# Frequency positions regrouped: the step with the two edge positions holds two pairs, the last step three

### Which function is being tuned?

```python
xh = jnp.fft.rfft2(x, axes=(1, 2), norm='ortho').reshape(B, H, Wf, 8, 96)
o1r = relu(xr @ w1[0] - xi @ w1[1] + b1[0])      # per block of 96 channels
o1i = relu(xi @ w1[0] + xr @ w1[1] + b1[1])
o2r = o1r @ w2[0] - o1i @ w2[1] + b2[0]
o2i = o1i @ w2[0] + o1r @ w2[1] + b2[1]
y = softshrink(o2r, 0.01) + 1j * softshrink(o2i, 0.01)
x = jnp.fft.irfft2(y, s=(H, W), axes=(1, 2), norm='ortho') + x
...
# layer 3: real values only
Xh = (f.real - f.imag)[:, :, :Wf]                # f = fft2(x)
spec = softshrink(relu(Xk @ w1[0] + b1[0]) @ w2[0] + b2[0], 0.01)
x = ifft2(spec).real + x
```

### Which lines change?

The grouping of the positions is changed: the step with the two edges now has halves of 2 positions (256 columns; the edges at slots 0 and 2, a plain position beside each), seven plain steps have halves of 4, and the last step holds five positions, 320 columns in each half. There are still 9 steps and the same number of columns in a layer. The edge step now treats its plain positions beside its edges on VectorE, GpSimd and ScalarE. The inverse has one tile of transposes more (26 for 25), and its later banks are in another order. The diff, with blank-line and comment context cut:

```diff
 SLOTS = KW + 1
-GROUPS = [(p, 4) for p in range(2, KW, 8)]
+GROUPS = [(p, min(4, (KW - p + 1) // 2)) for p in range(4, KW, 8)]
 EDGES = len(GROUPS) // 2
-GROUPS[EDGES:EDGES] = [(0, 1)]
+GROUPS[EDGES:EDGES] = [(0, 2)]
 COLS = [min(2 * n, KW - p) * HALF for p, n in GROUPS]
 LAG = [n * P - cols for (_, n), cols in zip(GROUPS, COLS)]
 N_G = len(GROUPS)
 def slots_b(g):
-    return 0 if g == EDGES else 1 + 4 * (g - (g > EDGES))
+    return 0 if g == EDGES else 2 + 4 * (g - (g > EDGES))
+def t_slot(k):
+    return {1: 2, 2: 1}.get(k, k)
 def b_tile(j):
 PLAIN = [g for g in range(N_G) if g != EDGES]
-T_TILES = [(g, t) for g in PLAIN for t in range(2)] + [(EDGES, 0)] + [(g, 2) for g in PLAIN[-1:] + PLAIN[:-1]]
+T_TILES = [(g, t) for g in PLAIN for t in range(2)] + [(EDGES, 0), (EDGES, 1)] + [(g, 2) for g in PLAIN[-1:] + PLAIN[:-1]]
 T_EDGE = T_TILES.index((EDGES, 0))
 T_BANKS = (0, 1, 2, 7, 3, 4, 5)
 N_TT = len(T_TILES)
+C_BANKS = (6, 3, 4, 5)
+C_BEHIND = [max([T_EDGE + 1] + [q for q in range(N_TT) if q != T_EDGE and T_BANKS[t_place(q) % len(T_BANKS)] == b])
+            for b in C_BANKS]
 T_FREED = [max([n + 1 for n in range(N_TILE - MLP_BANKS, N_TILE) if 8 - MLP_BANKS + n % MLP_BANKS == b] + [1]) for b in T_BANKS]
-
-
-def plain_tiles(s):
-    return sum(tiles(b) for b in range(s) if b % N_G != EDGES)
 def chunk_rows(k):
             return bank[:, 6 if q == T_EDGE else T_BANKS[t_place(q) % len(T_BANKS)], :]
         def c_bank(j):
-            return bank[:, (6, 7, 3, 4)[j % 4], :]
+            return bank[:, C_BANKS[j % 4], :]
         def d_banks(k):
             return [bank[:, 2 * (k % 3) + t, :] for t in range(2)]
             im, at = NSUM - 2 + p, t * n
             if q == T_EDGE:
                 last = copy(ZT[:, :, 0:2], t_bank(q)[:, 0:2 * CB].rearrange("p (s c) -> p c s", c=CB))
+            elif g == EDGES:
+                part = t_bank(q)[:, 0:2 * P].rearrange("p (s c) -> p c s", c=P)
+                copy(ZT[:, 0:P - CB, KW:KW + 2], part[:, CB:P])
+                copy(ZT[:, P - CB:CB, KW:KW + 2], t_bank(q)[:, 2 * P:3 * P].rearrange("p (s c) -> p c s", c=NB))
+                last = copy(ZT[:, :, 2:4], part[:, 0:CB])
             elif t < 2:
                 m = min(n, KW - p - at)
                 part = t_bank(q).rearrange("p (s c) -> p c s", c=P)[:, :, 0:m]
                 copy(ZT[:, 0:P - CB, im + at:im + at + m], part[:, CB:P])
                 last = copy(ZT[:, :, p + at:p + at + m], part[:, 0:CB])
             else:
-                part = t_bank(q).rearrange("p (s h c) -> p c h s", h=2, c=NB)
+                part = t_bank(q)[:, 0:n * P].rearrange("p (s h c) -> p c h s", h=2, c=NB)
                 if p + 2 * n <= KW:
                     last = copy(ZT[:, P - CB:CB, im:im + 2 * n].rearrange("p c (h s) -> p c h s", h=2), part)
                 else:
                 pool.wait_ge(mix_done, u * N_TILE + first_tile(s + 1))
                 pool.tensor_tensor(mark[:, s:s + 1], const[0:1, 0:1], const[0:1, 0:1], ALU.add)
                 q = prm[s // N_G % 2]
-                col_a = 8 if g == EDGES else 6
-                v = both(g)
-                last = pool.tensor_scalar(v, v, q[:, col_a:col_a + 1], None, ALU.add)
-                if g != EDGES:
-                    v = part_b(g)
-                    last = pool.tensor_scalar(v, v, q[:, 7:8], None, ALU.add)
+                parts = [(both(g), 6), (part_b(g), 7)]
+                if g == EDGES:
+                    parts = [(SA[:, 0:3:2, :], 8), (SA[:, 1:4:2, :], 6), (SB[:, 1, :], 7)]
+                for v, col in parts:
+                    last = pool.tensor_scalar(v, v, q[:, col:col + 1], None, ALU.add)
                 last.then_inc(bias_added, 1)
             def take_difference(u, i):
                     for i in range(min(n, KW - p - n) if t == 1 else n):
                         o = b_bank(j)[:, i * P:(i + 1) * P]
                         if t < 2:
-                            last = mm(o, T[:, p + t * n + i, 0:P], mat["dft_h"], start=True, stop=True)
+                            last = mm(o, T[:, t_slot(p + t * n + i), 0:P], mat["dft_h"], start=True, stop=True)
                         else:
-                            mm(o[0:NB], T[:, p + i, P:], mat["dft_h"], start=True, stop=True)
-                            last = mm(o[NB:P], T[:, min(p + n, KW - n) + i, P:], mat["dft_h"], start=True, stop=True)
+                            mm(o[0:NB], T[:, t_slot(p + i), P:], mat["dft_h"], start=True, stop=True)
+                            last = mm(o[NB:P], T[:, t_slot(min(p + n, KW - n) + i), P:], mat["dft_h"], start=True, stop=True)
                     last.then_inc(b_done, 1)
             def quad(o, r, c, m, col, v, start=False, stop=False):
                         pe.wait_ge(edge_done, (u + 1) * (NLAYER + 1))
                         pe.wait_ge(mlp_taken, (u + 1) * N_TILE)
                         for k, m in enumerate((mat["edge_lower"], mat["edge_upper"])):
-                            mm(o[:, k * CB:(k + 1) * CB], SA[:, k, :], mat["edge_a"], start=True, stop=False)
+                            mm(o[:, k * CB:(k + 1) * CB], SA[:, 2 * k, :], mat["edge_a"], start=True, stop=False)
                             last = mm(o[:, k * CB:(k + 1) * CB], SB[:, 0, :], m, start=False, stop=True)
                         last.then_inc(t_done, 1)
                         continue
                                    u * t_copies(N_TT - 1, t_engine(before)) + t_copies(before, t_engine(before)))
                     if t < 2:
                         pe.wait_ge(mlp_taken, u * N_TILE + first_tile(N_COMPLEX + g + 1))
-                    v = SB[:, slots_b(g):slots_b(g) + n, :] if t == 2 else SA[:, p + t * n:min(p + (t + 1) * n, KW), :]
-                    for i in range(v.shape[1]):
-                        last = pe.transpose(o[:, i * P:(i + 1) * P], v[:, i, :], mat["identity"])
+                    at, to = (slots_b(g), slots_b(g) + n) if t == 2 else (p + t * n, min(p + (t + 1) * n, KW))
+                    v = [(SB if t == 2 else SA)[:, i, :] for i in range(at, to)]
+                    if g == EDGES:
+                        v = [SA[:, 1, :], SA[:, 3, :], SB[:, 1, :]]
+                    for i in range(len(v)):
+                        last = pe.transpose(o[:, i * P:(i + 1) * P], v[i], mat["identity"])
                     last.then_inc(t_done, 1)
                 for j in range(N_C):
-                    needed = {0: T_EDGE, 1: T_EDGE + 2, 2: T_EDGE + 3, 3: T_EDGE + 4, (P - CB) // 4: N_TT - 1}.get(j)
+                    needed = {**dict(enumerate(C_BEHIND)), (P - CB) // 4: N_TT - 1}.get(j)
                     if needed is not None:
                         for e in range(2):
                             pe.wait_ge(t_taken[e], u * t_copies(N_TT - 1, e) + t_copies(needed, e))
             def add_re_bias(u, g):
                 act.wait_ge(diff_ready, u * N_G + (g + 1))
-                v, col = both(g)[0:CB], 4 if g == EDGES else 3
-                act.activation(v, v, ACT.Identity, bias=hprm[0:CB, col:col + 1]).then_inc(re_bias_added, 1)
+                parts = [(SA[0:CB, 0:3:2, :], 4), (SA[0:CB, 1:4:2, :], 3)] if g == EDGES else [(both(g)[0:CB], 3)]
+                for v, col in parts:
+                    last = act.activation(v, v, ACT.Identity, bias=hprm[0:CB, col:col + 1])
+                last.then_inc(re_bias_added, 1)
             def layers(u):
                 for s in range(N_STEP):
         @block.vector
         def _(dve):
-            def add_shrunk(u, s, n, t, v, q, hi, lo):
+            def add_shrunk(u, n, v, q, hi, lo):
                 rows = v.shape[0]
                 y = mlp_bank(n)[0:rows, 0:v.shape[1]]
                 dve.wait_ge(mlp_done, u * N_TILE + (n + 1))
                 dve.scalar_tensor_tensor(v, y, q[0:rows, hi:hi + 1], v, ALU.max, ALU.add).then_inc(upper_added, 1)
-                dve.wait_ge(upper_added, u * plain_tiles(N_STEP) + plain_tiles(s) + (t + 1))
+                dve.wait_ge(upper_added, u * N_TILE + (n + 1))
                 dve.scalar_tensor_tensor(v, y, q[0:rows, lo:lo + 1], v, ALU.min, ALU.add).then_inc(mlp_taken, 1)
             def add_edges(u, s, parts, factor):
                 n, e0 = first_tile(s), u * 2 * (NLAYER + 1) + 2 * (s // N_G)
+                plain = [SA[:, 1, :], SA[:, 3, :], SB[:, 1, :]]
                 for t, (rows, at, hi, lo) in enumerate(parts):
+                    v = plain[t][0:rows]
                     dve.wait_ge(mlp_done, u * N_TILE + (n + t + 1))
+                    dve.scalar_tensor_tensor(v, mlp_bank(n + t)[0:rows, P:2 * P], hi, v, ALU.max, ALU.add).then_inc(upper_added, 1)
                     last = dve.tensor_scalar(E[0:rows, at, :], mlp_bank(n + t)[0:rows, 0:P], hi, None, ALU.max)
                 last.then_inc(edge_step, 1)
+                dve.wait_ge(upper_added, u * N_TILE + (n + len(parts)))
                 dve.wait_ge(edge_step, e0 + 1)
                 for t, (rows, at, hi, lo) in enumerate(parts):
+                    v = plain[t][0:rows]
```

(13 more changed lines are left out.)

### What did one profiled run look like?

How to read it: one execution, slowest core, us unless ns; L and a number is a source line. 1 busy time by engine, 2 the same in 40 slices (tenths; PEclk the granted TensorE clock), 3 DMA queues, 4 the chain that set the end, 5 groups by cost and what they waited for, 6 DMA issues and landing times.

```text
span 5276.3 us, 109456 instructions
## 1 busy us (share of the span) xinstructions
PE 5138.0 (97%) x45296; PEld 3220.3 (61%) x45296; DVE 3228.2 (61%) x5565; ACT 1870.8 (35%) x3569; POOL 2718.1 (52%) x2132
## 2 busy tenths in 40 slices
PE   6999999999999999999999999999999999999999
PEld 4565565755657566574665756657566575664755
DVE  5575655756556565565656656566565665656556
ACT  2242332523325233252432424324243342433424
POOL 3826628266281753817538174481744717347163
PEclk9999999999999999999999999999999999999999
DMA  4022140221402214022140311403123140231203
GB/s 109 14 67 56 25 103 14 70 53 25 106 10 70 53 26 106 10 72 51 26 106 13 80 40 37 95 16 91 26 51 81 23 96 15 62 70 26 55 5 73
DMA packets 583284, 281.10 MB, mean 53 GB/s; under 512 B 551440, under 2 KB 558096, under 8 KB 582800
## 3 DMA queue, kind: packets, MB, share of 16 engines
q1 hardware_dynamic: 582800, 274.09, 22.5%
HBM read 122.23 MB, written 100.66 MB: 42 GB/s over the span
## 4 chain that ended last, share of the span: by engine, by line
PE 94%; DVE 3%; issue 1%; ACT 1%; DMA 0%; SPq 0%; POOL 0%; DVEq 0%; POOLq 0%; ACTq 0%
PE bank L513 58%; PE bank L487 7%; PE bank L705 7%; PE bank L504 4%; PE bank L634 4%; PE bank L640 3%; PE bank L719 3%; PE bank L694 3%; PE bank L721 3%; PE bank L507 2%; DVE S L810 1%; DVE S L812 1%; ACT O L764 1%; DMA T<-x 0%; DVE S L297 0%
## 5 line engine op out<-in xcount | busy, mean ns | idle before, releaser
L513 PE MATMUL bank<-S,M 64*64 64x512 f32 (+2 forms) x15552 | 1821.7, 550 | 62.8 <-DVE S L812 30.2
L513 PE MATMUL bank<-O,M 64*64 64x512 f32 (+2 forms) x15552 | 1819.2, 550 | 1.6
L810 DVE SCALAR_TENSOR_TENSOR S<-bank,prm,S 128x512 f32<-128x512 f32 (+1 forms) x1152 | 851.7, 739 | 1331.6 <-PE bank L513 1331.6
L764 ACT ACTIVATE O<-bank,prm 128x512 f32<-128x512 f32 (+1 forms) x1296 | 786.6, 645 | 2290.6 <-PE bank L513 2272.0
L513 PEld LDWEIGHTS bank<-S,M 64*64 64x64 f32 x15552 | 857.1, 132 | 861.4 <-issue 756.6
L513 PEld LDWEIGHTS bank<-O,M 64*64 64x64 f32 x15552 | 867.4, 132 | 693.8 <-issue 589.1
L441 POOL TENSOR_SCALAR S<-S,prm 128x1024 f32<-128x1024 f32 (+2 forms) x432 | 1116.1, 2584 | 0.0
L812 DVE SCALAR_TENSOR_TENSOR S<-bank,prm,S 128x512 f32<-128x512 f32 (+1 forms) x1152 | 858.6, 745 | 40.6
L437 POOL TENSOR_TENSOR mark<-const 1x1 f32<-1x1 f32 x432 | 79.8, 185 | 1282.7 <-PE bank L513 1282.7
L444 POOL TENSOR_SCALAR S<-S,prm 128x512 f32<-128x512 f32 x384 | 596.2, 1553 | 0.0
L412 POOL TENSOR_TENSOR w_in<-w_in,const 128x768 f32<-128x768 f32 x16 | 23.5, 1466 | 1054.5 <-DMA par_in<-par 1054.5
(11 more groups left out here) (68 smaller groups left out, 4625.1 us busy)
## 6 DMA issues: line engine op xcount, KB each, us to landing
T<-x SPq DMA_DIRECT2D x64, 768.0 KB, 9.0
T<-x SPq DMA_DIRECT2D x32, 1536.0 KB, 14.3
out<-ring_own SPq DMA_DIRECT2D x256, 192.0 KB, 3.2
out<-O SPq DMA_DIRECT2D x240, 192.0 KB, 3.2
ring_own<-S SPq DMA_DIRECT2D x336, 128.0 KB, 2.4
w_in<-w SPq DMA_DIRECT2D x48, 384.0 KB, 3.1
ring_own<-S SPq DMA_DIRECT2D x48, 112.0 KB, 2.3
out<-O SPq DMA_DIRECT2D x16, 144.0 KB, 2.4
```

The costliest lines, as they stand in the source:

```text
L513: return mm(o[c * NB:(c + 1) * NB], m[r * NB:(r + 1) * NB, col:col + NB], v[r * NB:(r + 1) * NB], start=start, stop=stop)
L764: act.activation(O1[s % 2][0:rows, t, 0:n], mix_bank(t)[0:rows, 0:n], ACT.Relu, bias=bias).then_inc(o1_ready, 1)
L810: dve.scalar_tensor_tensor(v, y, q[0:rows, hi:hi + 1], v, ALU.max, ALU.add).then_inc(upper_added, 1)
```

### What were the times without the change?

| | before |
|---|---|
| time, median of 3 runs | 5278.15 us (5277.78 to 5279.44) |
| time of the profiled execution | 5278.51 us |
| its span | 5276.3 us |
| TensorE busy | 5138.0 us (97%) |
| VectorE busy | 3228.2 us (61%) |
| GpSimd busy | 2718.1 us (52%) |
| ScalarE busy | 1870.8 us (35%) |
| chain that ended last | TensorE 94%, VectorE 3%, issue 1%, ScalarE 1% |

### Did it help?

Run time went down by 1.5%.

| | before | after |
|---|---|---|
| time, median of 5 runs | 5278.15 us (5277.78 to 5279.98) | 5199.2 us (5196.91 to 5199.75) |
| span of the profiled execution | 5276.3 us | 5197.4 us |
| ratio, with its 95% interval | | 0.9849 [0.9835, 0.9862] |

The account below looks back on a forecast made before the run. TensorE was taken to bound the layers: 0.96 + 0.86 - 0.1 = 1.72 us saved a layer, 82 us over 48 layers, with layer 3 and the inverse at zero, giving 5198 us, range 5178 to 5228 us.

Parts of the forecast that it names:

- With 256 columns both stretches of the edge step keep their length: Edge step, mix to mlp and mlp to next mix: stay 1.94 and 2.96 us, set by the other engines.
- 0.43 + 9 x 0.107 = 1.39 us: Edge step's mlp at 128 columns before the change: TensorE's work within the 2.96 us until the next mix.
- The added 0.1 us of the ninth set: Edge step's mix at 256 columns: only its ninth set grows, costing 0.1 us a layer.
- The last step's two terms, 0.96 and 0.86 us a layer: Last step: nine mix sets 0.107 us shorter each, 0.96; mlp stretch from 3.76 to perhaps 2.9 us, held by ScalarE, 0.86.
- Layer 3 and the inverse I put at zero: Layer 3 and inverse: some gain in layer 3 against more VectorE work there and one more tile to turn; net zero.
- The way to the other side: Edge step: six more VectorE operations, 2.1 us, might hold TensorE in all 48 layers, 99 us, giving 5295 us; doubted.

### Why was the prediction right, and where its terms were off?

(The edge step is the step with the two edge positions. A step's mix is its first product on TensorE, its mlp the second, issued beside and behind the next step's mix. Each has 36 matmul instructions of 64x64, of which four run at once; four such instructions are a set, or a pass, of 0.43 us at 512 columns.)

**The main cause is shown.** The gain is TensorE's time in the last step of each layer, whose products run over 320 columns instead of 448. With those products alone narrowed, and everything else as before, the kernel took 5193.15 us, 86.0 us less than before. The same columns put into the edge step cost next to nothing: with only the edge step's products widened from 128 to 256 columns it took 5284.49 us, 5.8 us more. The full change measured 5199.2 us, 79 us less. No work was saved on TensorE; columns were moved from a step that paid for each of them to a step in which time stood empty.

**"With 256 columns both stretches of the edge step keep their length": right in the length, half right in the reason.** Measured in layer 0: 1.94 us became 1.95, 2.96 became 2.97. The forecast gave this to the other engines alone, VectorE in the first stretch and ScalarE in the second. In the first it was right: in all 48 edge steps, before and after, the mlp starts 0.11 to 0.14 us after VectorE has freed its bank. In the second it was right for 128 columns only. With ScalarE's evictions cut, 128 columns still took 2.53 us, not the 1.4 or 1.7 of their columns, and 256 columns took 2.96 us with the cut and without it. So the stretch after the change is TensorE's own, and that it is as long as ScalarE's hold before is chance. In layers 1 and 2, where ScalarE had held it to 2.82 and 2.80 us only, it rose by 0.17 us.

**The step that failed is "0.43 + 9 x 0.107 = 1.39 us" as TensorE's own time of the short mlp.** TensorE alone takes 2.53 us there, and two things were left out. The larger: the mlp starts before the mix beside it, 512 columns wide, has issued its last products, and all but 8 of the mlp's 36 instructions start only when those have ended, 1.2 us after the mlp's first and not 0.43. The smaller, seen at 128 columns alone: the eight passes that follow take longer than their columns.

Read from a layer 0 of each kernel:

| mlp of | until the mix's last products end | the rest, measured | its 8 passes by columns | not filled |
|---|---|---|---|---|
| 128 columns, ScalarE's evictions cut | 1.24 us | 1.29 us | 0.85 us | 0.44 us |
| 256 columns, the same cut | 1.22 us | 1.74 us | 1.71 us | 0.03 us |
| 320 columns | 1.21 us | 2.04 us | 2.13 us | none |

For wide products the forecast's sum holds: 0.43 + 9 x 0.373 = 3.79 us at 448 columns, where 3.76 were measured.

The Trainium skill ("TensorEngine Tiling (Array Packing)", "Key Properties") says that tiles of the array operate independently and can run in parallel. The traces agree as to four at a time: at 512 columns four start within 0.02 us of each other and the next four 0.43 us later, so that a step of 72 lasts 7.7 us.

**The added 0.1 us of the ninth set did not appear.** The mix's last products run beside the 512 columns of the mlp before. From the edge step's mix to the mix two after it the time rose by 0.025 us on average, 1.2 us in all 48 layers, where 4.8 had been forecast.

**The last step's two terms, 0.96 and 0.86 us a layer, were mis-sized, above all the second.** In the kernel after, the first half of the last step fell by 1.05 us (7.19 to 6.14 from mix to mix) and the second by 0.51 (7.19 to 6.68), together 1.56 us instead of 1.82 in layers 0 and 1. The second ends at a mlp stretch of 3.25 us, forecast at 2.9 and held by ScalarE. It is TensorE's own: with only these products narrowed it was 3.28 us with ScalarE's work as before, and in the kernel after ScalarE's evictions are over 0.58 us before the next mix starts. In layer 2, where layer 3's products follow, the gain is 1.92 us (13.23 to 11.31). In sum the last steps gave (1.54 + 1.55 + 1.92) x 16 = 80 us where the terms came to 87, and the edge steps cost 1.2 us where they came to 4.8. So the total of 79.6 us, against 82 forecast, is closer than its terms: two errors of opposite sign lie in it.

**"Layer 3 and the inverse I put at zero": the sum held, by two terms that cancel, which is luck.** Layer 3 itself gained 9 us: its last step is 0.85 us shorter in each unit, and its edge step only 0.43 longer, since the product after it had been waiting for ScalarE in any case. That is 6.7 us; the rest was not taken apart, but the waits of its products for GpSimd fell from 4.6 us in all to 0.4. The transposes lost 9.9 us. Timelines of TensorE's first transposes and VectorE's last operation of layer 3 (start us, duration us), before:

```profile
1293.92 7.04 PE L694 MATMUL bank<-const,S 128*128 128x128 f32 x63
```
```profile
1296.74 0.68 DVE L812 SCALAR_TENSOR_TENSOR S<-bank,hprm,S 96x448 f32<-96x448 f32 x1
```

and after:

```profile
1273.86 3.08 PE L709 MATMUL bank<-const,S 128*128 128x128 f32 x24
1277.32 4.26 PE L709 MATMUL bank<-const,S 128*128 128x128 f32 x37 [0.39 <-DVE S L829]
```
```profile
1277.76 0.55 DVE L829 SCALAR_TENSOR_TENSOR S<-bank,hprm,S 96x320 f32<-96x320 f32 x1
```

VectorE ends its share of layer 3 4.45 us into the transposes (1278.31), where it was 3.50 us before (1297.42), and they now wait for it, 5.4 us in all against 1.4. These waits are 4 of the 9.9 us; the rest (there is one tile more, in other banks) was not taken apart.

**The way to the other side did not come about.** It was that VectorE's six further operations in the edge step would hold TensorE, up to 99 us. They take 0.34 us each, as forecast, and are done in time: in layer 0 VectorE had freed the edge step's first bank at 1095.58, and the mlp that wants it started at 1096.44.

**What stays open.** Why 128 columns leave 0.44 us unfilled is argued, not shown. Each round of four products waits for an earlier one. At 128 columns two rounds start 0.30 and 0.22 us after the pass before them, where a pass takes 0.11, and just before each TensorE's sequencer waits for the rounds' semaphore; at 256 columns the same two steps take 0.20 and 0.17 us, which a pass of 0.21 covers. That accounts for 0.3 us. Taking the round waits out was not tried, since quadrants of two rounds add into the same bank. That the mlp's later products wait for the end of the mix's last ones is read from their times, in every run the same 1.2 us, and was not tested by a change of its own.

### What carries over to other kernels?

A step that is shorter than the waits around it has free room, and columns are best moved into it from a step that runs at TensorE's full rate: here taking 128 columns out of the one saved 86 us, and putting them into the other cost 6. Measure the two halves apart. For the empty time look for a second limit under the one that the trace names: cutting ScalarE's 0.43 us left 2.53 us where 1.39 had been reckoned, and no wait in the profile said so. Count a narrow product's time from the end of the wide one that runs beside it. When other engines get the work that goes with it, look at the end of the stage, where VectorE's backlog comes due.

### What did the runs show of the hardware that was not expected?

One operation of VectorE, on 2 elements in each of 96 partitions, takes 1.4 us after (in 13 of its 16 executions; median 1420 ns) and took 0.16 us before (median 159 ns; in 4 of 16 it took 1.93 us). Timeline of the kernel after:

```profile
1265.69 1.54 POOL L462 TENSOR_TENSOR ring_own<-S,ring_own 96x640 f32<-96x640 f32 x1 [0.77 <-DMA ring_own<-S]
...
1265.81 1.44 DVE L860 SCALAR_TENSOR_TENSOR S<-E,S 96x2 f32<-96x2 f32 x1
```

It starts 0.12 us after a GpSimd operation and ends at 1267.25, 0.02 us after that ends. The Trainium skill ("SBUF — State Buffer", "SBUF: two separate sides") says that the port pair which GpSimd and a VectorE operation with two SBUF inputs share is an exclusive lock held for the whole instruction. The trace agrees, a GpSimd operation that reads SBUF against a VectorE one with both inputs there: in each of the 13 long executions the GpSimd operation had begun 0.12 to 0.15 us earlier, and VectorE's ended 0.02 us after it. The step's new timing has put the two on top of each other in 13 units, and since VectorE is idle for only 0.3 of the 12.5 us from there to its last operation of layer 3, the 1.26 us are part of the backlog that the transposes then wait for.

A second one is not explained by it. In layers 0 to 2 the VectorE operation on one column after the edges takes 1.23 us in 30 of 48 executions and 0.21 us in most others; in the long ones a GpSimd operation begins 0.11 us after it and goes on for 1.7 us beyond its end. No wait of TensorE for VectorE in these layers shows in the profile.
